# Gate weights applied per expert row, and accumulating gathers for the combine of a fused attention and top-2 expert kernel

## What was changed

Rows in `xs_d` grow from 1024 to 1088 bytes. ScalarE appends to each row the exponentials of the token's eight gate logits less their maximum, and those of the logits in sorted order. In each expert block VectorE makes one scale per row from them (the expert's exponential over one plus that of the second best), and the copy of y out of PSUM multiplies by it instead of by a constant. The gathers no longer write buffers of their own: they add to x1 in SBUF in the DMA itself (`compute_op=ALU.add`), four tiles to a part. A part waits only for the blocks that hold rows of tokens up to its own, by running counts that the attention stage keeps. The multiplications and additions behind the gathers are gone. The chain on VectorE that makes the gather indices moves from ahead of the first expert block into blocks 19 and 20. The block loops of TensorE and VectorE are written out; those of ScalarE and SyncE stay loops with the first and last pass written out.

```diff
+EXTRA = 32
...
-    xs_d = nc.dram_tensor("xs_d", (E * REGION, 2 * D), fp16, kind="Internal").ap()
+    xs_d = nc.dram_tensor("xs_d", (E * REGION, D + EXTRA // 2), u32, kind="Internal").ap()
...
+            def gate_weights(b, r):
+
+                act.wait_ge(s_pick, b * 5 + 2)
+                act.activation(less_max[:, :], top[:, :, 0:1].rearrange("p q k -> p (q k)"), ACT.Copy, scale=-1.0
+                               ).then_inc(s_less_max, 1)
+                act.wait_ge(s_less_max, b + 1)
+                for q in range(QT):
+                    extra = rows[:, r, q, ROW:FULL].bitcast(fp32)
+                    act.activation(extra[:, 0:E], logits[:, q, :], ACT.Exp, bias=less_max[:, q:q + 1])
+                    last = act.activation(extra[:, E:2 * E], top[:, q, :], ACT.Exp, bias=less_max[:, q:q + 1])
+                last.then_inc(s_ex, 1)
 
...
+                if g == 3 and alive(b - 3):
+                    gate_weights(b - 3, (n // GROUPS + 1) % 2)
...
-            act.wait_ge(s_diff, 1)
-            act.activation(kept["e_top"][:, :], kept["e_top"][:, :], ACT.Exp).then_inc(s_expd, 1)
-            act.wait_ge(s_expd, 1)
-            act.activation(scrap[:, :], kept["e_top"][:, 0:1], ACT.Silu)
+            act.activation(scrap[:, :], col(EXP_SCALE), ACT.Silu)
...
+                    if r == 1:
+                        dve.wait_ge(s_place, b + 1)
+                        dve.tensor_copy(kept["counts"][:, pair, :], next_row[0:1, None, :])
...
+        done_w = w_all[1][:, 0:E - 2, :, :].rearrange("p e k n -> p (e k n)").bitcast(fp32)
+        x1_sb = done_w[:, 0:TILES * D].rearrange("p (t d) -> p t d", d=D)
+        assert TILES * D <= (E - 2) * 3 * DC * H // 2
...
-            before_last = sp.value_load(limits[0:1, 0:1], min_val=1, max_val=NB)
-            sp.compute_val(before_last * 16)
-            sp.wait_ge(s_ys, before_last * 16)
-            for i in (*LATE, *SHARED):
-                sp.dma_start(x1_sb[:, tiles(i), :], x1_t[:, tiles(i), :]).then_inc(s_x1_in[i], 16)
-            for i in (*EARLY, *LATE[:2], SHARED[0], *LATE[2:], *SHARED[1:]):
-                sp.wait_ge(s_sum[i], 1)
+            for i in range(PARTS):
+                sp.wait_ge(s_high_in[i], 16 * PW)
...
-            before_last = pool.value_load(limits[0:1, 0:1], min_val=1, max_val=NB)
-            in_all = pool.value_load(limits[0:1, 1:2], min_val=1, max_val=NB)
-
-            pool.compute_val(before_last * 16)
-            pool.wait_ge(s_rows, 1)
-            pool.wait_ge(s_ys, before_last * 16)
+            pool.wait_ge(s_need, 1)
+
+            def blocks_written(i, k):
+
+                n = pool.value_load(need[0:1, i, k:k + 1], min_val=1, max_val=NB)
+                pool.compute_val(n * 16)
+                pool.wait_ge(s_rows, 1)
+                pool.wait_ge(s_ys, n * 16)
+
+            def own_rows(i):
+                if i == 0:
+                    blocks_written(i, 0)
+                pool.dma_start(x1_sb[:, tiles(i), :], x1_t[:, tiles(i), :]).then_inc(s_x1_in[i], 16)
+
+            def add_rows(i, k):
+                blocks_written(i, k)
+                if k == 0:
+                    pool.wait_ge(s_x1_in[i], 16)
+                else:
+                    pool.wait_ge(s_low_in[i], 16 * PW)
+                for t in range(i * PW, (i + 1) * PW):
+                    pool.indirect_dma_start(x1_sb[:, t, :], None, ys_d,
+                                            bass.IndirectOffsetOnAxis(ap=y_at[:, k, t:t + 1], axis=0),
+                                            compute_op=ALU.add).then_inc((s_low_in, s_high_in)[k][i], 16)
+
+            own_rows(0)
             for i in range(PARTS):
-                if i in EARLY:
-                    pool.dma_start(x1_sb[:, tiles(i), :], x1_t[:, tiles(i), :]).then_inc(s_x1_in[i], 16)
-                for t in range(i * PW, (i + 1) * PW):
-                    pool.indirect_dma_start(y_low[:, t, :], None, ys_d,
-                                            bass.IndirectOffsetOnAxis(ap=y_at[:, 0, t:t + 1], axis=0)
-                                            ).then_inc(s_low_in[i], 16)
-            for i in EARLY:
-                pool.wait_ge(s_low_in[i], 16 * PW)
-                for t in range(i * PW, (i + 1) * PW):
-                    last = pool.tensor_scalar(y_low[:, t, :], y_low[:, t, :], mix[:, 0, t:t + 1], 0.0,
-                                              ALU.mult, ALU.add)
-                last.then_inc(s_weighed, 1)
-                pool.wait_ge(s_weighed, i - EARLY[0] + 1)
-                pool.wait_ge(s_x1_in[i], 16)
-                pool.tensor_tensor(x1_sb[:, tiles(i), :], y_low[:, tiles(i), :], x1_sb[:, tiles(i), :], ALU.add
-                                   ).then_inc(s_early, 1)
-            pool.compute_val(in_all * 16)
-            pool.wait_ge(s_rows, 1)
-            pool.wait_ge(s_ys, in_all * 16)
-            for t in range(TILES):
-                pool.indirect_dma_start(y_high[t // cut][:, t % cut, :], None, ys_d,
-                                        bass.IndirectOffsetOnAxis(ap=y_at[:, 1, t:t + 1], axis=0)
-                                        ).then_inc(s_high_in[t // PW], 16)
-            for i in SHARED:
-                pool.wait_ge(s_weighed_low, i - SHARED[0] + 1)
-                pool.wait_ge(s_x1_in[i], 16)
-                pool.tensor_tensor(x1_sb[:, tiles(i), :], y_low[:, tiles(i), :], x1_sb[:, tiles(i), :], ALU.add
-                                   ).then_inc(s_low_sum, 1)
-            for i in SHARED:
-                pool.wait_ge(s_low_sum, i - SHARED[0] + 1)
-                pool.wait_ge(s_weighed_high, i - SHARED[0] + 1)
-                high, at = y_high[i * PW // cut], slice(i * PW % cut, i * PW % cut + PW)
-                pool.tensor_tensor(x1_sb[:, tiles(i), :], high[:, at, :], x1_sb[:, tiles(i), :], ALU.add
-                                   ).then_inc(s_sum[i], 1)
+                if i + 1 < PARTS:
+                    own_rows(i + 1)
+                add_rows(i, 0)
+            for i in range(PARTS):
+                add_rows(i, 1)
...
-                    pe.reg_mov(carried[1], held[BU - 1])
-
-            passes(pe, step)
+                    held[0], held[-1] = held[BU], held[BU - 1]
+
+            for it in range(PASSES):
...
-            def y_out(b):
+            def y_out(b, n):
 
                 act.wait_ge(s_y_ps, b + 1)
+                act.wait_ge(s_y_scale, b + 1)
                 if not is_first(b):
                     act.wait_ge(s_ys, b * 16)
                 for q in range(TBT):
-                    last = act.activation(y_sb[:, q, :], ps_y[q][:, 0:D], ACT.Copy, scale=Y_INV)
+                    last = act.activation(y_sb[:, q, :], ps_y[q][:, 0:D], ACT.Copy, scale=y_scale[:, n % BU, q:q + 1])
                 last.then_inc(s_y, 1)
...
-            y_out(NB - 1)
-            for i in SHARED:
-                act.wait_ge(s_low_in[i], 16 * PW)
-                for t in range(i * PW, (i + 1) * PW):
-                    last = act.activation(y_low[:, t, :], y_low[:, t, :], ACT.Copy, scale=mix[:, 0, t:t + 1])
-                last.then_inc(s_weighed_low, 1)
-            for i in SHARED:
-                act.wait_ge(s_high_in[i], 16 * PW)
-                for t in range(i * PW, (i + 1) * PW):
-                    high = y_high[t // cut][:, t % cut, :]
-                    last = act.activation(high, high, ACT.Copy, scale=mix[:, 1, t:t + 1])
-                last.then_inc(s_weighed_high, 1)
+            y_out(NB - 1, BU - 1)
...
+            def row_weights(b, n, it):
+
+                dve.wait_ge(s_xr[n % BU], (it + n // BU) * 16 + 16)
+                if not (isinstance(it, int) and it == 0 and n < BU):
+                    dve.wait_ge(s_y, b - BU + 1)
+                e = dve.value_load(eid[0:1, bass.ds(b, 1)], min_val=0, max_val=E - 1)
+                extra = x_rows[:, n % BU, :, ROW:ROW + EXTRA].bitcast(fp32)
+                dve.tensor_scalar(gate_sum[:, 0, :], extra[:, :, E + 1:E + 2].rearrange("p q k -> p (q k)"), 1.0, None,
+                                  ALU.add).then_inc(s_gate_sum, 1)
+                dve.wait_ge(s_gate_sum, b * 2 + 1)
+                dve.reciprocal(gate_sum[:, 1, :], gate_sum[:, 0, :]).then_inc(s_gate_sum, 1)
+                dve.wait_ge(s_gate_sum, b * 2 + 2)
+                dve.scalar_tensor_tensor(y_scale[:, n % BU, :],
+                                         extra[:, :, bass.ds(e, 1)].rearrange("p q k -> p (q k)"), Y_INV,
+                                         gate_sum[:, 1, :], ALU.mult, ALU.mult).then_inc(s_y_scale, 1)
+
...
+            def combine(i):
+
+                if i == 0:
+                    link(dve.tensor_tensor(which[:, :, :], flat_kt(chosen)[:, :, None].to_broadcast(per_choice),
+                                           expert_ids[:, None, :].to_broadcast(per_choice), ALU.is_equal))
+                if i == 1:
+                    link(dve.tensor_tensor(which[:, :, :], which[:, :, :], delta[:, None, :].to_broadcast(per_choice),
```

(177 more changed lines are left out.)

## What the kernel has to compute

```python
x = x + attention(layernorm(x), adj, Wq, Wk, Wv)          # this sum is x1 in the kernel
xf = layernorm(x)
gate_logits = xf @ gate_w.T
weights, indices = top_k(gate_logits, 2)
weights = softmax(weights, axis=-1)
combine = zeros((N, E)).at[arange(N)[:, None], indices].add(weights)
for e in range(E):
    h = silu(xf @ w1[e].T) * (xf @ w3[e].T)
    y = h @ w2[e].T
    out = out + combine[:, e:e + 1] * y
x = x + out
```

## Baseline

| | us |
|---|---|
| median of 3 runs (1356.19 to 1359.05) | 1357.47 |
| time of the profiled execution | 1355.62 |
| span of its trace | 1353.7 |
| TensorE busy in the whole span | 1246.9 (92%) |
| TensorE busy from 838 to 1323 us (485 us) | 480.59 |
| VectorE busy there | 188.67 |
| ScalarE busy there | 196.16 |
| store of 256 KB to DRAM from SyncE (x1), issue to landing, median | 2.1 |
| store of a 512 KB part of `out` from 1250 us on, issue to landing, median | 4.2 |

### One profiled run, no edit

The page is one execution under the profiler, slowest core; times in us unless marked ns, Lnnn a source line. Parts: engine busy times, 40 slices in busy tenths (PEclk is TensorE's granted clock), DMA queues, the critical chain, the costliest instruction groups (busy, mean ns, idle before and its releaser), DMA issues. The chain is left out here.

```text
span 1353.7 us, 32852 instructions
## 1 busy us (share of the span) xinstructions
PE 1246.9 (92%) x11620; PEld 1093.6 (81%) x11621; DVE 957.1 (71%) x1785; ACT 693.0 (51%) x1090; POOL 400.8 (30%) x316
## 2 busy tenths in 40 slices
PE   2899999999999999999999854999999999999990
PEld 1788888888888888888888743888888888888880
DVE  5789999999999999999999965333333333333334
ACT  2746666666666666666666532343343444434342
POOL 3500001220122112211221355999920000002787
PEclk7999999999999999999999986999999999999996
DMA  9611002020031030200310315544411111112735
GB/s 321 208 31 34 17 9 87 32 82 21 25 94 32 9 87 32 83 20 25 94 33 9 102 59 167 156 136 161 132 40 45 46 39 39 46 39 92 233 91 190
DMA packets 99606, 108.24 MB, mean 80 GB/s; under 512 B 6144, under 2 KB 91392, under 8 KB 99520
## 3 DMA queue, kind: packets, MB, share of 16 engines
q1 hardware_dynamic: 77776, 60.84, 14.8%
q0 software_dynamic: 10048, 34.87, 8.0%
q10 hardware_dynamic: 11696, 11.27, 2.5%
HBM read 67.64 MB, written 39.32 MB: 79 GB/s over the span
## 5 line engine op out<-in xcount | busy, mean ns | idle before, releaser
L1454 DVE SCALAR_TENSOR_TENSOR ps_ab<-act_a,ps_ab 128x256 f32<-128x256 f32 x234 | 100.3, 429 | 296.4 <-ACT act_a L1392 296.2
L583 PE MATMUL ps_out<-val_hi,p_hi 128*128 128x257 f16 x1024 | 281.1, 275 | 5.0 <-DVE x_io L856 4.1
L556 PE MATMUL ps_scores<-qT_hi,kT_lo 128*128 128x256 f16 x1024 | 279.0, 273 | 0.0
L556 PE MATMUL ps_scores<-qT_lo,kT_hi 128*128 128x256 f16 x1024 | 279.0, 272 | 0.0
L583 PE MATMUL ps_out<-val_hi,p_lo 128*128 128x257 f16 x1024 | 279.0, 272 | 0.0
L556 PE MATMUL ps_scores<-qT_hi,kT_hi 128*128 128x256 f16 x1024 | 279.0, 272 | 0.0
L583 PE MATMUL ps_out<-val_lo,p_hi 128*128 128x256 f16 x1024 | 277.4, 271 | 0.0
L1310 PE MATMUL ps_ab<-xs_t_hi,w_hi 128*128 128x256 f16 x936 | 256.1, 274 | 2.6 <-DVE xs_t_lo L1448 2.6
L1310 PE MATMUL ps_ab<-xs_t_lo,w_hi 128*128 128x256 f16 x936 | 255.9, 273 | 0.0
L1310 PE MATMUL ps_ab<-xs_t_hi,w_lo 128*128 128x256 f16 x936 | 255.9, 273 | 0.0
L1392 ACT ACTIVATE act_a<-ps_ab 128x256 f32<-128x256 f32 x234 | 89.7, 383 | 290.9 <-PE ps_ab L1310 290.9
(11 more groups left out here) (202 smaller groups left out, 2254.7 us busy)
## 6 DMA issues: line engine op xcount, KB each, us to landing
stage<-in_adj SPq DMA_DIRECT2D x64, 256.0 KB, 5.3
stage<-in_w_t POOLq DMA_DIRECT2D x21, 768.0 KB, 5.1
ys_d<-zero SPq DMA_DIRECT2D x6, 1664.0 KB, 14.5
x_rows<-xs_d SPq DMA_DIRECT2D x39, 256.0 KB, 2.7
ys_d<-y_sb ACTq DMA_DIRECT2D x39, 256.0 KB
t_sb<-in_x SPq DMA_DIRECT2D x8, 512.0 KB, 8.5
x_io<-in_x SPq DMA_DIRECT2D x16, 256.0 KB, 3.0
x_d<-x_io SPq DMA_DIRECT2D x16, 256.0 KB, 2.1
```

Source lines behind the costliest of these rows:

```text
L556: last = pe.matmul(ps_s[n % 2][:, s, :], kT[a][:, c, kt * P:(kt + 1) * P], q_t[w][:, r, c, :], start=(i == 0), stop=(i == len(terms) - 1))
L583: last = pe.matmul(ps_o[q][:, 0:width], (p_hi, p_lo)[a][:, slot, s * QB + q * P:s * QB + (q + 1) * P], val[w][:, kt, 0:width], start=(g == ...
L1454: dve.scalar_tensor_tensor(hid[hc % BU], act_a[:, hc % BU, :], H_SCALE, ps_ab[hc % BU][:, 1, :], ALU.mult, ALU.mult).then_inc(s_hid, 1)
```

## On the chip

Change in run time: -0.48%.

The changed kernel took 1350.37 us (median of 5 runs, 1349.99 to 1350.73). The kernel before took 1356.19 us beside it on the same chip (median of 5, 1355.84 to 1359.05). The ratio is 0.9952, with a 95% interval of 0.9937 to 0.9967: about 0.5% faster, where about 2% was forecast. The span of the profiled execution went from 1353.7 to 1348.3 us.

A forecast was written before the change was run, and what follows sets the result against it. TensorE was taken to bound the kernel up to 1323 us, then the combine to 1353.7 us. Gains of 26 and about 3 us, less 1 us charged, gave 28 us less: median near 1329.5 us, range 1322 to 1343.

The forecast's parts named there:

- The combine leaves the end: End of kernel: gathers and stores finish under the last padding blocks, leaving the last block's y; span 1327.7 us, 26 us less.
- The index chain leaves the start of the blocks: Kernel start: first hidden values wait for the index chain until 836.39 us; moving it gives about 3 us.
- The small operations fit into idle time: Expert blocks: small ScalarE and VectorE operations fit idle time (VectorE busy 188.67 of 485 us); 1 us charged, longer rows included.
- A gather takes 1.25 us: Combine: at 1.25 us per gather, lower and upper sets are done near 1300 us, under the last padding blocks.
- The way to a slower kernel: Combine: adding gathers hold GpSimd 2.5 us, 64 take 160 us from about 1205 us; median near 1374 us; slower overall 0.09.
- Loops written out might starve TensorE of instructions: Block loops: written-out loops could starve TensorE for instructions; called a smaller risk, without a size or chance of its own.

## Review

### Why the time fell by 0.5% and not by 2%

**The main cause.** The change puts three two-element VectorE operations into each of 39 expert blocks, and while GpSimd splits the expert weights, in blocks 1 to 10, up to about 991 us, one of them waits for a GpSimd instruction to end. In nine of these ten blocks of the changed kernel that was the scale, which took 2.75 to 2.83 us and otherwise takes 0.16 us; in the tenth the sum took 2.82 us. The ten blocks took 14.8 us on average instead of 12.7 us, 21.4 us in all. Moving the tile of the sum and its reciprocal from SBUF to PSUM, with nothing else changed, took the kernel from 1350.37 us to 1330.07 us (ratios to the kernel before of 0.9952 and 0.9799). Adding the same three operations, with the load of the expert's number, to the kernel before took it from 1357.74 us to 1376.74 us.

**The forecast and its steps.** The forecast was 1329.5 us, between 1322 and 1343 us. It was wrong in size, and one term carried the miss.

- *The combine leaves the end, -26 us.* This held. The last copy of y stood 30.2 us before the end of the span and stands 3.5 us before it, -26.7 us, where the forecast left 4.2 us.
- *The index chain leaves the start of the blocks, -3 us.* This held as well: the first block's y was copied 1.8 us earlier (847.5 us against 849.3 us), although the first transposes began 0.96 us later, at 826.72 us: 2.7 us in all.
- *The small operations fit into idle time, and cost 1 us with the longer rows.* This is the step that failed: they cost 25 us. Without them and with a constant scale the kernel took 1324.98 us, against 1350.37 us. The argument was that VectorE is busy for only 188.67 of 485 us. That average said nothing of whether an operation can start when its turn comes. About 20 us of the 25 are the wait for GpSimd. The other 5 us remain with the sum in PSUM, and the traces put them at the longer copies of y. They offset a gain elsewhere: a block outside GpSimd's work takes 12.33 us in the changed kernel without the scales, against 12.49 us before. The written-out loops are the likely source of that gain, which was not tested apart.
- *A gather takes 1.25 us, so that the train ends near 1300 us.* A gather that adds took 1.85 us, and without the addition 1.25 us again. The last one started at 1339.56 us, 5 us before the last block's y left PSUM. This was mis-sized, and even plain gathers, with the sum in PSUM, started the last one only at 1304.71 us, as GpSimd stood idle between them for 26.5 us. But it stayed hidden: with the sum in PSUM, dropping the addition moved the kernel from 1330.07 to only 1329.53 us. The way to a slower kernel, 2.5 us per gather, did not come.
- *Loops written out might starve TensorE of instructions.* They did not: TensorE was busy for 151.1 of 152 us in the kernel without the scales, which keeps them written out.

**Why ten blocks in a row met the wait.** The trace before already held the sign. In the kernel before, the first operation of VectorE's index chain started at 829.06 us and took 3.01 us, while GpSimd was splitting weights. The operation behind it, and GpSimd's subtraction:

```profile
832.10 0.69 DVE L1479 TENSOR_TENSOR which<-which,delta 128x512 f32<-128x512 f32 x1
```

```profile
827.05 4.47 POOL L1230 TENSOR_TENSOR w_lo<-stage,w_hi 128x1536 f16<-128x1536 f32 x1
```

Two operations of one shape took 3.01 and 0.69 us, and the first ended 0.55 us after GpSimd's subtraction did (831.52 us): a little less than the 0.69 us that such an operation takes by itself. The matter could be read there: VectorE's other operations in a block read PSUM and took 0.43 and 0.42 us, with GpSimd at work or idle, and the new ones were the first in the blocks to read SBUF alone. With GpSimd at work for 141 of 152 us, some wait was likely. It then repeated: in the changed kernel GpSimd's subtraction came every 7.3 us (850.43, 857.73, 865.14 us), a held scale ended with it at 853.55 us, and the next block's scale was ready 11.9 us later, at 865.43 us, 0.3 us into the next but one subtraction. It looks as if each wait set the phase for the next: most of the blocks ran at 14.6 to 14.8 us, twice GpSimd's period. When GpSimd was done the same operations took 0.16 us and the blocks 12.5 us.

The Trainium skill states the rule, in SBUF — State Buffer, section Who interferes with whom: a VectorE instruction with two SBUF inputs contends with a GpSimd instruction that reads SBUF, one in a two-port mode (which tensor_scalar can enter) contends with GpSimd too, and whichever of the two issues first keeps the other blocked for its whole instruction, while one with at most one SBUF input outside those modes is not. The traces agree: a scale that started 0.29 us into the subtraction's 3.10 us took 2.83 us, the sum took up to 3.03 us where it came first (the operations added to the kernel before), and with the sum in PSUM neither was held (156 and 164 ns).

**What stays open.** The 5 us that the scales cost beyond the wait are put down to the longer copies of y by the traces alone: each copy takes 91 ns more with a scale per partition, two in a block, and TensorE goes on 0.18 us later behind them. No run changed the copy by itself. The load of the expert's number was ruled out, since without it the kernel took 1330.04 us against 1330.07 us. Why the reciprocal is never held, and whether a lock of the two trains would come at other periods, no run tested.

### What to carry to other kernels

Before adding a VectorE operation on SBUF to a pipelined block, however small, ask what GpSimd is doing at that time: its price can be up to the length of GpSimd's instruction, not its own, and two periodic trains can fall into step so that every block pays, as ten blocks in a row did here. Busy shares do not show this; a look for operations of one shape and two durations does. Here an operand in a free PSUM bank avoided it (1350.37 to 1330.07 us), and in the blocks where GpSimd was idle the operations took 0.16 us wherever their data lay.

### What the runs showed of the hardware

- A VectorE scalar_tensor_tensor of 128x2 elements with two inputs in SBUF, which usually takes 0.16 us, took 2.83 us when it started 0.3 us into a GpSimd tensor_tensor of 3.10 us. A tensor_scalar from SBUF to SBUF was held in the same way (2.84 us); a reciprocal from SBUF to SBUF never was (165 to 167 ns), and a scale that started inside a DMA issue of GpSimd was not either (0.16 us in nine blocks).
- An indirect DMA of 128 rows of 1 KB that adds to SBUF cost GpSimd 1.85 us from start to start, 1.25 us without the addition.
- A ScalarE copy of 128x256 from PSUM takes 0.472 us with a scale per partition and 0.381 us with a constant one. The Trainium skill, in ScalarE: Activation LUTs, section What ACT_TABLE_LOAD costs, puts a per-partition operand at about 93 ns; the 91 ns here agree.
